# GNN kernel, attention pass: the wait for landed rows on TensorE instead of VectorE, the gating of the one-hots on ScalarE instead of VectorE

## The chip, the cores and the metric

One Trainium2 chip; the kernel runs on one of its cores. The core has five engines that run their own instruction streams and meet through semaphores: TensorE (PE for its matmuls, PEld for its weight loads in the profile), VectorE (DVE), ScalarE (ACT), GpSimd (POOL) and SyncE (SP). The metric is the device time of one execution in microseconds.

## The reference

Four graph layers run over 6250 nodes of 128 features and 106250 edges, each followed by a residual sum and a layer norm. The change lies in the first one, the gated attention:

```python
q = x[dst] @ Wq.T
k = x[src] @ Wk.T
v = x[src] @ Wv.T
logits = jnp.sum(q * k, axis=-1, keepdims=True) / np.sqrt(D)
msg = jax.nn.sigmoid(logits) * v
agg = jax.ops.segment_sum(msg, dst, num_segments=N)
out = agg @ Wo.T + bo
```

The other three (a GAT layer with softmax, a GIN layer, two relational layers) and the node stages between them stay as they are.

## The kernel before

The edges are sorted by destination and cut into 832 tiles of 128. Nodes are cut into 49 blocks of 128. A tile that touches two blocks is worked on once for each, so there are 880 *items* (tile and block); four items make a *unit*, so a pass has 220 units. Before each pass the list `K.numbers` holds, for every item, its block (row `BLOCK_NO`), its slot in the ring of 64 gathered tiles (row `SLOT_NO`) and how many units of four tiles must have landed for it (row `LANDED`). An engine that needs such a number reads it into registers with a TENSOR_LOAD in its own instruction queue.

The attention pass is `attention_items`. The engines run the same loop of steps, each with its stages at a lag written out in `stages(...)`. In step n:

- GpSimd (`gather_tiles`, L719) issues four indirect DMAs per unit of tiles; from the 17th unit on it first waits for `summed`, the semaphore that TensorE raises after the sums of a unit. SyncE (`tell_landed`, L729) turns the DMAs' own semaphores into the count `landed`.
- VectorE does, in this order: the first addition into the accumulator for unit n-4 (`add`, L878, waits for `summed`), the one-hots of unit n (`members`, L752), the second addition, the four `products` of unit n-2 (L813: query row times gathered row), the third addition, the row sums `logits` (L820), the fourth addition, and `gates` of unit n-2 (L825: one-hots times gate).
- TensorE does `turn` of unit n (L841: four transposes of the one-hots, waits for `member_ready`), `queries` of unit n-1 (L849: turned one-hots times the block's rows of `K.own`), and `sums` of unit n-3 (L858: gated one-hots times gathered rows).
- ScalarE does `copy_turned` (L789: transposes from PSUM to SBUF) and, one unit behind it, `sigmoid` (L794).

`queries` begins with `block_numbers` (L699, one TENSOR_LOAD on TensorE), `sums` with `tile_slots` (L734, one). `products` begins with `tile_slots` on VectorE and then with `after_landed` (L741):

```python
def after_landed(eng, K, g, landed, u):
    units = eng.value_load(K.numbers[LANDED:LANDED + 1, bass.ds(u.at(UNIT, UNIT - 1), 1)], min_val=1, max_val=g.tile_units)
    eng.wait_ge(landed, units)
```

That is a TENSOR_LOAD, two register instructions (the second with an assertion of the bounds) and a wait. The GIN and relational passes (`sum_items`, L922) already call `after_landed` on TensorE.

Of the kernel before, what the change touches and what calls it, by code (L numbers as in the profile page):

```python
# [4 lines left out]
P = 128  # L5
# [3 lines left out]
ALU = mybir.AluOpType  # L9
# [13 lines left out]
UNIT = 4  # L23
RING = 4
# [28 lines left out]
def after(eng, sem, u, back=0, per=1, upto=None):  # L53

    value = u.at(per, (upto if upto is not None else per) - back * per)
    if isinstance(value, int) and value <= 0:
        return
    eng.wait_ge(sem, value)  # L58

def pipeline(eng, total, per, longest, step, peel=2):

    full = total // per
    for n in range(peel * per):
        step(Step(n // per, n % per, per))
    with eng.Fori(peel, full) as i:
        for s in range(per):
            step(Step(i, s, per))
    for n in range(full * per, total + longest):  # L70
        step(Step(n // per, n % per, per))

def stages(total, *parts):

    def step(u):
        for lag, stage in parts:
            v = u.back(lag)
            if v.exists(total):
                stage(v)  # L80
    return step
# [615 lines left out]
def block_numbers(nc, engine, K, g, u, units=1):  # L697

    return nc.values_load_multi_w_load_instructions(  # L699
        K.numbers[BLOCK_NO:BLOCK_NO + 1, bass.ds(u.at(UNIT), units * UNIT)], engines=(engine,), min_val=0, max_val=g.blocks - 1,  # L700
        skip_runtime_bounds_check_because="items are numbered within the blocks")[1]
# [22 lines left out]
def tell_landed(sp, g, gathered, landed):  # L724

    slots = TILE_RING // UNIT
    for v in range(g.tile_units):
        sp.wait_ge(gathered[v % slots], (v // slots + 1) * 16 * UNIT)
        sp.sem_inc(landed, 1)  # L729
# [9 lines left out]
# [6 lines that stand above are left out]
def at_slot(K, slot, n):  # L745
    return K.ring[:, bass.ds(slot, 1), 0:n].rearrange("p a d -> p (a d)")

def member(nc, K, u, out=None):

    shape = [P, UNIT, P]
    return nc.vector.tensor_tensor(K.member[:, u.s % RING, :, :] if out is None else out, bcast(K.col[:, :], 1, UNIT),  # L752
                                   K.node[:, bass.ds(u.at(UNIT), UNIT)].unsqueeze(2).broadcast_to(shape), ALU.is_equal)

def attention_items(nc, g, K, x_table):

    with ExitStack() as ctx:
        M = Memory(nc, ctx, K, "attn")
        gathered = [M.sem(f"gathered{s}") for s in range(TILE_RING // UNIT)]  # L760
        landed, member_ready, turned, turned_out = (M.sem(n) for n in ("landed", "member", "turned", "turned_out"))
        query_ready, product_ready, logit_ready, gate_ready = (M.sem(n) for n in ("query", "product", "logit", "gate"))
        gated_ready, summed, added, cleared = (M.sem(n) for n in ("gated", "summed", "added", "cleared"))
        member_b = M.sb("member_b", [P, RING, UNIT, P], BF16)
        member_t = M.sb("member_t", [P, 2, UNIT, P])
        product = M.sb("product", [P, UNIT, P])
        logit, gate = M.sb("logit", [P, 2, UNIT]), M.sb("gate", [P, 2, UNIT])
        gated = M.sb("gated", [P, 2, UNIT, P])
        view = lambda bank: bank[:, :].rearrange("p (k d) -> p k d", k=UNIT)
        turned_view = lambda u: K.bank[u.s % 2][:, :].bitcast(BF16)[:, 0:UNIT * P].rearrange("p (k d) -> p k d", k=UNIT)  # L770
        bank_q, bank_s = K.bank[2:4], K.bank[4:6]
        N = g.units
        opened = M.sem("opened")
        block = ctx.enter_context(nc.Block())

        @block.gpsimd
        def _(pool):
            gather_tiles(nc, pool, K, g, x_table, K.src_tile, gathered, summed, opened)

        @block.sync  # L780
        def _(sp):
            tell_landed(sp, g, gathered, landed)

        @block.scalar
        def _(act):
            def copy_turned(u):
                after(act, turned, u)
                after(act, query_ready, u, 2)
                nc.scalar.copy(member_t[:, u.s % 2, :, :], turned_view(u)).then_inc(turned_out, 1)  # L789

            def sigmoid(u):
                after(act, logit_ready, u)
                after(act, gated_ready, u, 2)
                nc.scalar.activation(gate[:, u.s % 2, :], logit[:, u.s % 2, :], ACT.Sigmoid).then_inc(gate_ready, 1)  # L794

            pipeline(act, N, RING, 3, stages(N, (2, copy_turned), (3, sigmoid)))

        @block.vector
        def _(dve):
            nc.vector.memset(K.acc[:, :, :], 0.0).then_inc(cleared, 1)  # L800

            def members(u):
                after(dve, turned, u, RING)
                after(dve, gated_ready, u, RING)
                member(nc, K, u, member_b[:, u.s, :, :]).then_inc(member_ready, 1)

            def products(u):
                slot = tile_slots(nc, mybir.EngineType.DVE, K, u)
                after_landed(dve, K, g, landed, u)
                after(dve, query_ready, u)  # L810
                after(dve, logit_ready, u, 1)
                for k in range(UNIT):
                    last = nc.vector.tensor_tensor(product[:, k, :], bank_q[u.s % 2][:, k * P:(k + 1) * P],  # L813
                                                   at_slot(K, slot[k], D), ALU.mult)
                last.then_inc(product_ready, 1)

            def logits(u):
                after(dve, product_ready, u)
                after(dve, gate_ready, u, 2)
                nc.vector.tensor_reduce(logit[:, u.s % 2, :], product[:, :, :], AX.X, ALU.add).then_inc(logit_ready, 1)  # L820

            def gates(u):
                after(dve, gate_ready, u)
                after(dve, summed, u, 2)
                nc.vector.tensor_tensor(gated[:, u.s % 2, :, :], member_b[:, u.s, :, :],  # L825
                                        gate[:, u.s % 2, :].unsqueeze(2).broadcast_to([P, UNIT, P]),
                                        ALU.mult).then_inc(gated_ready, 1)

            dve.wait_ge(cleared, 1)

            add = add_sums(nc, dve, K, g, summed, added, bank_s)
            pipeline(dve, N, RING, 4, stages(N, (4, add(0)), (0, members), (4, add(1)), (2, products), (4, add(2)),
                                             (2, logits), (4, add(3)), (2, gates)))

        @block.tensor
        def _(pe):
            def turn(u):
                after(pe, member_ready, u)
                after(pe, turned_out, u, 2)
                for k in range(UNIT):  # L840
                    last = nc.tensor.transpose(turned_view(u)[:, k, :], member_b[:, u.s, k, :], K.ident_b[:, :])  # L841
                last.then_inc(turned, 1)

            def queries(u):
                b = block_numbers(nc, mybir.EngineType.PE, K, g, u)
                after(pe, turned_out, u)
                after(pe, product_ready, u, 2)
                for k in range(UNIT):
                    last = nc.tensor.matmul(bank_q[u.s % 2][:, k * P:(k + 1) * P], member_t[:, u.s % 2, k, :],  # L849
                                            at_block(K.own, b[k], D), start=True, stop=True)  # L850
                last.then_inc(query_ready, 1)

            def sums(u):
                slot = tile_slots(nc, mybir.EngineType.PE, K, u)
                after(pe, gated_ready, u)
                after(pe, added, u, 2, per=UNIT)
                for k in range(UNIT):
                    last = nc.tensor.matmul(bank_s[u.s % 2][:, k * P:(k + 1) * P], gated[:, u.s % 2, k, :],  # L858
                                            at_slot(K, slot[k], D), start=True, stop=True)
                last.then_inc(summed, 1)  # L860

            pipeline(pe, N, RING, 3, stages(N, (0, turn), (1, queries), (3, sums)))
# [954 lines left out]
```

## Time and profile before

| | us |
|---|---|
| median of three runs | 6523.32 (6523.26 to 6528.59) |
| profiled execution, its own time | 6525.71 |
| its span, first to last instruction | 6523.8 |
| one-hots of the attention pass, first to last start | 122.0 to 1306.1 |
| gathers of the attention pass, first to last start | 116.0 to 1245.3 |
| last sums of the attention pass start | 1322.3 |

The span is the time from the first to the last instruction on the core; 1.9 us lie around it. Times in the rows below count from the start of the span. The attention pass takes about 1.2 of the 6.5 ms. "Granted clock" is the share of TensorE's full clock that it was given: 1.00 is 2.4 GHz and 0.50 is 1.2 GHz; it switches between these two, so a mean of 0.74 is about half the time at each. In the timeline, the number in square brackets is the idle time of the engine before a row and what ended it. "issue" stands for time in which the profile sees nothing waited for: there the engine's queue was busy with register or branch instructions, which are not counted as busy. A row of a stretch of time gives its bounds and length, then the busy time (and instructions) of PE, PEld, DVE, ACT and POOL in it, the granted clock, the DMA engines' busy share and GB/s. The rows themselves stand in a section ahead of the prediction.

### The profile page before, as it was taken

Reading aid. Unit: us, or ns where it says so; the run is one execution under the profiler, and the core shown is the slowest. Engines: PE = TensorE matmul, PEld = TensorE weight load, DVE = VectorE, ACT = ScalarE, POOL = GpSimd, SP = SyncE. Lnnn points to the kernel's source line nnn. Section 1 sums busy time; section 2 is a strip of 40 time slices with the busy share of each in tenths; the row PEclk is TensorE's granted clock in tenths of the full one; section 3 lists DMA queues with packets and bytes.
Section 4 is the critical chain, followed back from the end, with each engine's and each line's share of the span. In section 5 each row is a group of like instructions: output and inputs, shape, how many; then the busy total and the mean of one; then the engine's idle time right before and its main releaser. Section 6 shows DMA issues by size and latency. Waiting matters only on the chain. (4 is left out here: it accounts for less than half of the span.)

```text
span 6523.8 us, 96974 instructions
## 1 busy us (share of the span) xinstructions
PE 3252.5 (50%) x16357; PEld 2655.8 (41%) x16358; DVE 3384.0 (52%) x10614; ACT 1022.8 (16%) x4116; POOL 4258.7 (65%) x4707
## 2 busy tenths in 40 slices
PE   4666666694444444403444446744444484444441
PEld 4555555543444444402333334433333343333331
DVE  5666666665666666674333335733333343333334
ACT  1111111133444444410000001400000020000000
POOL 3777777436766666536777775477777707777773
PEclk9777777755666656655555556855555585555555
DMA  2111111101211111111111112311111141111111
GB/s 56 49 48 48 48 48 48 31 17 45 56 50 49 50 49 49 40 34 47 52 53 52 53 53 67 135 53 53 52 53 53 52 162 54 53 53 52 53 53 41
DMA packets 210936, 352.96 MB, mean 54 GB/s; under 512 B 99057, under 2 KB 130820, under 8 KB 210692
## 3 DMA queue, kind: packets, MB, share of 16 engines
q0 software_dynamic: 134656, 279.65, 15.4%
q1 hardware_dynamic: 72332, 69.45, 3.1%
q10 hardware_dynamic: 3704, 1.63, 0.1%
q14 instruction: 216, 1.77, 0.1%
q8 instruction: 28, 0.46, 0.0%
HBM read 289.23 MB, written 61.20 MB: 54 GB/s over the span
## 5 line engine op out<-in xcount | busy, mean ns | idle before, releaser
L922 PE MATMUL bank<-ring,member 128*128 x5280 | 1355.2, 438 | 1977.0 <-SPq L729 1402.3
L878 DVE TENSOR_TENSOR acc<-acc,bank 128x128 f32 x3520 | 1005.0, 286 | 2036.2 <-PE bank L922 1617.0
L922 PEld LDWEIGHTS bank<-ring,member 128*128 128x128 f32 x5280 | 1166.1, 325 | 2165.7 <-issue 2165.7
L719 POOL DMA_INDIRECT ring<-rel_table,rel_tile x1664 | 1571.5, 944 | 667.3 <-issue 503.1
L1012 POOL DMA_INDIRECT ring<-soft_table,row_numbers x880 | 852.3, 969 | 391.0 <-issue 265.6
L719 POOL DMA_INDIRECT ring<-in_x,src_tile x832 | 844.4, 1015 | 290.5 <-issue 266.6
L719 POOL DMA_INDIRECT ring<-gin_table,src_tile x832 | 786.4, 945 | 258.3 <-issue 251.4
L1140 PE MATMUL bank<-ring,member 128*128 128x132 f32 x1760 | 426.4, 417 | 613.2 <-ACT member L1078 477.0
L1140 PEld LDWEIGHTS bank<-ring,member 128*128 128x128 f32 x1760 | 375.3, 311 | 633.6 <-issue 535.2
L752 DVE TENSOR_TENSOR member<-col,node 128x512 f32<-128x512 f32 x660 | 455.0, 690 | 39.7 <-issue 39.5
L849 PE MATMUL bank<-own,attn_member_t 128*128 x1760 | 364.8, 372 | 59.6 <-issue 53.8
L858 PE MATMUL bank<-ring,attn_gated 128*128 x1760 | 350.4, 365 | 7.0 <-DVE attn_gated L825 5.8
L849 PEld LDWEIGHTS bank<-own,attn_member_t 128*128 128x128 f32 x1760 | 310.0, 265 | 104.4 <-issue 104.4
L858 PEld LDWEIGHTS bank<-ring,attn_gated 128*128 128x128 f32 x1760 | 327.7, 278 | 19.7 <-issue 13.0
L813 DVE TENSOR_TENSOR attn_product<-bank,ring 128x128 f32<-128x128 f32 x880 | 194.6, 283 | 233.3 <-SPq L729 179.1
L1267 DVE TENSOR_TENSOR acc<-acc,bank 128x132 f32 x880 | 255.6, 290 | 106.9 <-issue 5.2
L841 PE MATMUL bank<-ident_b,attn_member_b 128*128 128x128 bf16 x880 | 104.0, 252 | 354.5 <-DVE attn_member_b L752 354.5
L1532 POOL TENSOR_TENSOR ring<-ring,affine 128x128 f32<-128x128 f32 x147 | 66.7, 453 | 282.4 <-DVE ring L1483 238.4
L841 PEld LDWEIGHTS bank<-ident_b,attn_member_b 128*128 128x128 bf16 x880 | 58.5, 109 | 404.4 <-DVE attn_member_b L752 273.9
L794 ACT ACTIVATE attn_gate<-attn_logit 128x4 f32<-128x4 f32 x220 | 45.2, 205 | 1021.3 <-DVE attn_logit L820 1021.3
L1368 ACT ACTIVATE rel_nodes_root<-rel_nodes_moments,eps 128x1 f32<-128x1 f32 x49 | 14.4, 295 | 1124.7 <-DVE rel_nodes_moments L1363 1124.7
L1603 ACT COPY rel_nodes_x_t<-bank 128x128 f32<-128x128 f32 x49 | 13.0, 265 | 1109.9 <-PE bank L1654 1109.9
(264 smaller groups left out, 4371.0 us busy)
## 6 DMA issues: line engine op xcount, KB each, us to landing
ring<-rel_table,rel_tile POOLq DMA_INDIRECT x1664, 2.5
rel_table<-gin_nodes_rows SPq DMA_DIRECT2D x49, 512.0 KB, 2.6
rel_table<-rel_nodes_rows SPq DMA_DIRECT2D x49, 512.0 KB, 2.6
ring<-soft_table,row_numbers POOLq DMA_INDIRECT x880
ring<-in_x,src_tile POOLq DMA_INDIRECT x832, 2.5
ring<-gin_table,src_tile POOLq DMA_INDIRECT x832, 2.5
soft_table<-attn_nodes_rows SPq DMA_DIRECT2D x49, 68.0 KB, 1.6
ring<-soft_table SPq DMA_DIRECT2D x49, 64.0 KB, 2.0
```

Of the source, the lines that this page charges most:

```text
L719: pool.indirect_dma_start(out=K.ring[:, at % TILE_RING, 0:D], out_offset=None, in_=table, in_offset=bass.IndirectOffsetOnAxis(ap=index[:, ...
L752: return nc.vector.tensor_tensor(K.member[:, u.s % RING, :, :] if out is None else out, bcast(K.col[:, :], 1, UNIT), K.node[:, bass.ds(u.a ...
L813: last = nc.vector.tensor_tensor(product[:, k, :], bank_q[u.s % 2][:, k * P:(k + 1) * P], at_slot(K, slot[k], D), ALU.mult)
L841: last = nc.tensor.transpose(turned_view(u)[:, k, :], member_b[:, u.s, k, :], K.ident_b[:, :])
L849: last = nc.tensor.matmul(bank_q[u.s % 2][:, k * P:(k + 1) * P], member_t[:, u.s % 2, k, :], at_block(K.own, b[k], D), start=True, stop=True)
L858: last = nc.tensor.matmul(bank_s[u.s % 2][:, k * P:(k + 1) * P], gated[:, u.s % 2, k, :], at_slot(K, slot[k], D), start=True, stop=True)
L878: nc.vector.tensor_tensor(into, into, banks[u.s % 2][:, k * P:(k + 1) * P], ALU.add).then_inc(added, 1)
L922: last = nc.tensor.matmul(banks[u.s % 2][:, k * P:(k + 1) * P], K.member[:, u.s, k, :], at_slot(K, slot[k], D), start=True, stop=True)
L1012: pool.indirect_dma_start(out=K.ring[:, u.s * CHUNK + k, 0:ROW1], out_offset=None, in_=table, in_offset=bass.IndirectOffsetOnAxis(ap=index ...
L1140: last = nc.tensor.matmul(sum_of(j, k), K.member[:, j, k, :], K.ring[:, u.s * CHUNK + j * UNIT + k, 0:W], start=True, stop=True)
L1267: nc.vector.tensor_tensor(into, into, sum_of(j, k), ALU.add).then_inc(added, 1)
L1532: nc.gpsimd.tensor_tensor(o, norm[:, u.s, :], affine[1][:, :], ALU.add).then_inc(j, 1)
```

## The change

Two pieces of VectorE's work in the attention pass go to other engines.

- `after_landed` is no longer called by VectorE's `products` but by TensorE's `queries`, after `block_numbers` and before the wait for the turned one-hots. `queries` of a unit comes one step ahead of the `products` of that unit.
- `gates` is no longer one VectorE instruction over 128x512 but four ScalarE activations over 128x128, each with the gate of its tile as a per-row scale, at ScalarE's lag 3, behind `sigmoid` of the same unit. Its waits (`gate_ready`, `summed` of two units back) and its signal `gated_ready` are the same.

```diff
@@ ScalarE @@
+            def gates(u):
+                after(act, gate_ready, u)
+                after(act, summed, u, 2)
+                for k in range(UNIT):
+                    last = nc.scalar.mul(gated[:, u.s % 2, k, :], member_b[:, u.s, k, :], gate[:, u.s % 2, k:k + 1])
+                last.then_inc(gated_ready, 1)
+
-            pipeline(act, N, RING, 3, stages(N, (2, copy_turned), (3, sigmoid)))
+            pipeline(act, N, RING, 3, stages(N, (2, copy_turned), (3, sigmoid), (3, gates)))
@@ VectorE @@
             def products(u):
                 slot = tile_slots(nc, mybir.EngineType.DVE, K, u)
-                after_landed(dve, K, g, landed, u)
                 after(dve, query_ready, u)
                 after(dve, logit_ready, u, 1)
...
-            def gates(u):
-                after(dve, gate_ready, u)
-                after(dve, summed, u, 2)
-                nc.vector.tensor_tensor(gated[:, u.s % 2, :, :], member_b[:, u.s, :, :],
-                                        gate[:, u.s % 2, :].unsqueeze(2).broadcast_to([P, UNIT, P]),
-                                        ALU.mult).then_inc(gated_ready, 1)
-
...
             pipeline(dve, N, RING, 4, stages(N, (4, add(0)), (0, members), (4, add(1)), (2, products), (4, add(2)),
-                                             (2, logits), (4, add(3)), (2, gates)))
+                                             (2, logits), (4, add(3))))
@@ TensorE @@
             def queries(u):
                 b = block_numbers(nc, mybir.EngineType.PE, K, g, u)
+                after_landed(pe, K, g, landed, u)
                 after(pe, turned_out, u)
                 after(pe, product_ready, u, 2)
```

TensorE's queue, inside the loop, from the transposes of one step to the sums of the same step, before the change. ISA is a register instruction. The names in brackets are those of the semaphores' first owners: order_scattered0 is `member_ready` here, attn_product is `product_ready`, order_opened is `turned_out`, attn_added is `added`, attn_gated is `gated_ready`.

```order
L841 MATMUL bank<-ident_b,attn_member_b 128x128 [waits order_opened,order_scattered0]
L841 MATMUL bank<-ident_b,attn_member_b 128x128 x3
L699 TENSOR_LOAD numbers
L849 ISA [waits attn_product,order_opened]
L849 MATMUL bank<-own,attn_member_t 128x128
...
L734 TENSOR_LOAD numbers
L858 ISA [waits attn_added,attn_gated]
L858 MATMUL bank<-ring,attn_gated 128x128
```

The same place after it (the transposes are L840 now; order_reloaded is `landed`):

```order
L840 MATMUL bank<-ident_b,attn_member_b 128x128 [waits order_opened,order_scattered0]
L840 MATMUL bank<-ident_b,attn_member_b 128x128 x3
L699 TENSOR_LOAD numbers
L741 TENSOR_LOAD numbers
L741 ISA x2
L849 ISA [waits attn_product,order_opened,order_reloaded]
L849 MATMUL bank<-own,attn_member_t 128x128
...
L734 TENSOR_LOAD numbers
L858 ISA [waits attn_added,attn_gated]
L858 MATMUL bank<-ring,attn_gated 128x128
```

A load, two register instructions and a third wait now stand between the transposes and the queries; the queue does not come to any of them before the transposes, which wait for the one-hots, have been issued.

VectorE's queue, inside the loop, around the products and the last addition of a step; rows with - are only before, rows with + only after:

```order
 L734 TENSOR_LOAD numbers
-L741 TENSOR_LOAD numbers
-L741 ISA x2
...
+L819 ISA
+L819 TENSOR_TENSOR attn_product<-bank,ring 128x128
...
+L826 TENSOR_REDUCE attn_logit<-attn_product 128x4
 L878 ISA
 L878 TENSOR_TENSOR acc<-acc,bank 128x128
-L825 TENSOR_TENSOR attn_gated<-attn_member_b,attn_gate 128x512
 L699 TENSOR_LOAD numbers
```

The load of `LANDED` and the gating are gone from it; everything else keeps its order.

## Rows read from the trace of the kernel before

**Rows 1.** Line L752: count, ns min/median/max, first and last start us.

```profile
L752 DVE TENSOR_TENSOR attn_member_b<-col,node x220: 683/692/694, 122.0 to 1306.1; 128x512 bf16<-128x512 f32 x110
```

**Rows 2.** VectorE by line, 100 to 1340: count, busy us, mean ns, idle before.

```profile
L878 DVE TENSOR_TENSOR acc<-acc,bank 128x128 f32 x880 | 247.2, 281 | 131.7 <-PE bank L858 99.8 <-issue 30.5
L813 DVE TENSOR_TENSOR attn_product<-bank,ring 128x128 f32<-128x128 f32 x880 | 194.6, 283 | 233.3 <-SPq L729 179.1 <-issue 51.7 <-PE bank L849 2.5
```

**Rows 3.** Line L878: what ended its idle time (us, times).

```profile
  PE bank L858: 99.8, 141
```

**Rows 4.** Timeline of one step: start, duration, instructions, idle before.

```profile
202.99 0.69 DVE L752 TENSOR_TENSOR attn_member_b<-col,node 128x512 bf16<-128x512 f32 x1
...
203.74 0.40 PE L841 MATMUL bank<-ident_b,attn_member_b 128*128 128x128 bf16 x4 [1.19 <-DVE attn_member_b L752]
...
204.44 1.15 PE L849 MATMUL bank<-own,attn_member_t 128*128 x8 [0.30 <-issue]
204.93 0.88 DVE L813 TENSOR_TENSOR attn_product<-bank,ring 128x128 f32<-128x128 f32 x4 [1.05 <-issue]
...
205.64 1.15 PE L858 MATMUL bank<-ring,attn_gated 128*128 x8
...
206.88 0.69 DVE L825 TENSOR_TENSOR attn_gated<-attn_member_b,attn_gate 128x512 f32<-128x512 bf16 x1
207.78 0.29 DVE L878 TENSOR_TENSOR acc<-acc,bank 128x128 f32 x1 [0.21 <-issue]
```

**Rows 5.** Four stretches: busy time of each engine and the granted clock.

```profile
203.00:208.00 5.00, 2.70 (x20) 2.16 (x20) 3.67 (x11) 0.72 (x2) 3.78 (x5) 1.00 0.19 52
922.60:928.20 5.60, 4.38 (x20) 3.83 (x20) 3.67 (x11) 0.72 (x2) 4.11 (x4) 0.50 0.16 47
100.00:1330.00 1230.00, 804.31 (x4483) 691.00 (x4483) 832.43 (x2449) 171.75 (x466) 850.95 (x855) 0.74 0.16 45
...
3000.00:4000.00 1000.00, 435.94 (x1697) 375.12 (x1696) 377.89 (x1061) 0.00 (x0) 755.90 (x802) 0.51 0.18 53
```

**Rows 6.** Timeline of another step, columns of rows 4.

```profile
922.59 0.69 DVE L752 TENSOR_TENSOR attn_member_b<-col,node 128x512 bf16<-128x512 f32 x1
...
923.34 0.60 PE L841 MATMUL bank<-ident_b,attn_member_b 128*128 128x128 bf16 x4 [1.19 <-DVE attn_member_b L752]
...
924.04 2.07 PE L849 MATMUL bank<-own,attn_member_t 128*128 x8
...
925.90 1.91 PE L858 MATMUL bank<-ring,attn_gated 128*128 x8
...
927.96 0.29 DVE L878 TENSOR_TENSOR acc<-acc,bank 128x128 f32 x1 [0.80 <-PE bank L858]
928.25 0.69 DVE L752 TENSOR_TENSOR attn_member_b<-col,node 128x512 bf16<-128x512 f32 x1
```

**Rows 7.** Timeline: one-hots at both ends of a step with the loop's branch.

```profile
219.14 0.69 DVE L752 TENSOR_TENSOR attn_member_b<-col,node 128x512 bf16<-128x512 f32 x1
...
225.21 0.69 DVE L752 TENSOR_TENSOR attn_member_b<-col,node 128x512 bf16<-128x512 f32 x1
```

**Rows 8.** ScalarE by line, 100 to 1340, columns of rows 2.

```profile
L789 ACT CAST attn_member_t<-bank 128x512 f32<-128x512 bf16 x220 | 128.7, 585 | 19.9 <-issue 10.0 <-PE bank L841 9.9
L794 ACT ACTIVATE attn_gate<-attn_logit 128x4 f32<-128x4 f32 x220 | 45.2, 205 | 1021.3 <-DVE attn_logit L820 1021.3
```

**Rows 9.** Line L741 on TensorE's queue, columns of rows 1.

```profile
L741 PEldq FUSED_REGOPS  x1296: 46/151/165, 2971.5 to 6424.4; - x186
L741 PEldq TENSOR_LOAD <-numbers x660: 477/481/494, 2970.9 to 6423.8; - x165
L741 PEldq SEQ_ASSERT  x660: 22/23/26, 2971.7 to 6424.6; - x165
```

**Rows 10.** Line L734 on TensorE's queue, columns of rows 1.

```profile
L734 PEldq TENSOR_LOAD <-numbers x880: 327/499/508, 130.8 to 6423.1; - x176
```

**Rows 11.** The page: the gathers of this pass, columns of rows 2.

```profile
L719 POOL DMA_INDIRECT ring<-in_x,src_tile x832 | 844.4, 1015 | 290.5 <-issue 266.6
```

## The prediction

> **What bounds the attention pass now.** The change touches one pass, so the question is what sets the length of one of its 220 steps. The one-hots of a step, one VectorE instruction each, start between 122.0 and 1306.1 [rows 1], so a step takes (1306.1 - 122.0) / 219 = 5.41 us on average. Three readings answer what it is made of.
>
> First VectorE's lines in the pass [rows 2]. They show idle time before two of its operations: 233.3 us before the products, put down mostly to SyncE's landing count, and 131.7 us before the additions, of which 99.8 us are put down to TensorE's sums, on 141 occasions [rows 3]. The first is misread by its name: in the timeline the idle time before the products is 1.05 us, with "issue" beside it [rows 4], and 233.3 / 220 = 1.06 us, so it is the same in every step. A real wait for DMAs would vary. It is the queue time of the two register loads ahead of the products, `tile_slots` and `after_landed`. Landings hold nobody up.
>
> Second, two steps in the timeline. In the one at 203 us TensorE has its full clock [rows 4, 5]. Its sums end at 205.64 + 1.15 = 206.79, but the next step's first addition starts only at 207.78, after VectorE's gating (to 207.57) and its register load. Here VectorE's own queue is the bound: 207.78 + 0.29 - 202.99 = 5.08 us from one-hots to one-hots. In the one at 922 us the clock is half [rows 5, 6]. The sums end at 925.90 + 1.91 = 927.81 and the addition follows at 927.96, released by them. The step takes 928.25 - 922.59 = 5.66 us.
>
> Third, what closes that second kind of step. It is a ring through two engines: one-hots (VectorE) release the transposes (TensorE), behind which in TensorE's own order come queries and sums, whose end releases the first addition (VectorE), behind which in VectorE's order come the next one-hots. In numbers at half clock [rows 6]: one-hots 0.69, to the transposes 0.06, transposes to queries 924.04 - 923.34 = 0.70, queries to sums 1.86, sums 1.91, to the addition 0.15, addition to one-hots 0.29: sum 5.66, the whole step. At full clock the same ring is 0.69 + 0.06 + 0.70 + 1.20 + 1.15 + 0.15 + 0.29 = 4.24 us [rows 4], under VectorE's 5.08. So **about 141 steps of 220 are set by the ring and 79 by VectorE**. Every fourth step has the loop's branch in it; at half clock that one is 225.21 - 219.14 = 6.07 us [rows 7], so the mean at half clock is (3 x 5.66 + 6.07) / 4 = 5.76.
>
> **What comes off VectorE.** The gating is 0.69 us of VectorE's queue, and the `LANDED` chain most of the 1.05 us of idle time before the products (the slot load, under way while an addition runs, stays). Taking 0.69 and some 0.9 off 5.08 leaves 3.5 us. That is a gain only where VectorE is the bound, and there only down to the ring: 5.08 to 4.24 if nothing else changed.
>
> **What goes onto ScalarE.** Four activations over 128x128 in each step. None like them is in this pass; one over 128x4 takes 205 ns and the cast over 128x512 takes 585 ns [rows 8], so each lies between these, near 0.3, and four take 1.2 us (0.8 to 2.3). With the cast and the sigmoid ScalarE is then busy 2.0 us of a step, 3.1 at most, under the ring. On the path: the gating of a unit begins when the row sums are done and the sigmoid has run, and the sums of that unit come in the next step of TensorE behind transposes and queries. In the step at 203 us the products start at 204.93; with the `LANDED` chain gone they start near 204.0, the gate is ready near 205.9, the gated one-hots near 207.1, and their sums are due in TensorE after 209.5. Behind the four activations in ScalarE's order is the next `copy_turned`, due for the queries a step later; it ends near 207.7 and is needed after 209. I cost this move at nothing; its cover is 1.5 us at least.
>
> **What goes onto TensorE.** This is the term that decides. The transposes wait for the one-hots, and TensorE's queue is issued in order, so `block_numbers`, which stands behind them, starts only then: this is the "issue" gap of 0.30 us between transposes and queries [rows 4], part of the fixed 0.70. The `LANDED` load, its two register instructions, its assertion and the wait stand in the same place, so they lie in the ring, fully, in every step. TensorE shows them in the later passes: load 481 ns, the long register instruction 151, the short one 46, assertion 23 [rows 9], 0.70 us without the gaps between instructions. With the gaps: the last `tile_slots` load of the program starts at 6423.1 and takes 0.50 [rows 10], the assertion behind it starts at 6424.6 [rows 9], so the chain adds about 0.9 to 1.0, and the third wait about 0.1. I take **1.0 us**. Low end 0.55 (a load of 327 ns, the shortest [rows 10], and no gaps), high end 1.1. A gain is excluded, since nothing is taken from TensorE. Queued behind it are the queries and the sums of two units earlier; the first addition, and with it the one-hots, wait for those.
>
> The landing wait itself is satisfied: the gathers take 844.4 us and 266.6 us of issue between them for 832 [rows 11], 1.34 each and 5.3 a unit, and are opened by the sums of four units back, so it has over a step in hand before the queries ask. At the very start a few us may be lost, as TensorE asks one step earlier.
>
> **The sum.** A ring-bound step becomes 1.0 longer. A VectorE-bound one becomes the ring: 4.24 + 1.0 = 5.24 instead of 5.08. At unchanged clock: 141 x 1.0 + 79 x 0.16 = 154 us. But the clock will not stay. Averaged over the branch, a step is about 5.34 at full clock and 6.76 at half. Over the pass the granted clock is 0.74, about half the time at each level; in the GIN pass, where each group of matmuls waits for its tiles, it is 0.51 [rows 5]. I take this, as the mean of gaps and work is nearer to the slow step. Then 220 x (6.55 - 5.41) = **+251 us**. All slow gives 220 x (6.76 - 5.41) = +297. The profiled execution's span is 6523.8 and 1.9 lie around it: 6525.7 + 251 = 6776.7; it stands 2.4 above the median of the runs, so the forecast is **6774 us**.
>
> The Trainium skill ("TensorE: Matmul & The Clock Gate", section "A second HAM failure mode: psum-queue depth-cycling") says that TensorE, idling often for short times between groups of matmuls, swings between its two clocks and loses throughput; the pass's mean of 0.74 made of 1.00 and 0.50 agrees [rows 5]. Without any effect on the clock the sum would be the +154 above.
>
> **Rivals.** (A) *The ring with the clock as it is*: +128 to +154, 6665 us. For it: the density of matmuls falls only from 20 in 5.41 us to 20 in about 6. Against it: the swing already stands between the two levels, where little tips it. Chance 0.20.
>
> (B) *VectorE is the bound, and relieving it pays*: VectorE has the largest sum of work and queue time, 5.08 of the 5.41. Its 1.6 us would go and the gathers would be next: 844.4 + 266.6 = 1111 us [rows 11] from their first start at 116.0; they end at 1227 and the last sums start four short steps later, near 1243, instead of at 1322.3. That is -79: 6444 us. It decides if TensorE's register chain is hidden behind queued matmuls, that is, if the transposes no longer wait for one-hots. Against it are the 141 waits for the sums [rows 3] and the closed sum of 5.66 [rows 6]. The Trainium skill ("Perfetto Trace Analysis", section "Optimizing Scalar/DVE Operations") advises moving work to ScalarE if VectorE is saturated; by VectorE's 79 steps that holds for a third of them. Chance 0.07.
>
> (C) *The chain costs only its low end*, 0.55: 141 x 0.55 - 79 x (5.08 - 4.79) = +55, at unchanged clock: 6578 us. Chance 0.06.
>
> (D) *A new wait*: the landing count, asked a step earlier and with the sums behind it, is late in every step and so delays the gathers that the sums open. One microsecond a step on top gives +470, 6990 us. Against it is the slack above. Chance 0.04.
>
> The forecast itself (clock 0.50 to 0.62) has 0.63, and its own range is 6710 to 6825. That holds most of it; with (A) and part of (C) the range 6600 to 6835 should hold the time 8 times in 10. A change of 0.2% is about what a measurement of this kernel can tell from none. Faster has (B)'s 0.07, the same a 0.02 out of (C), slower the rest, 0.91.
>
> **What would show it.** In the changed profile: the idle time before the products on VectorE falls from 1.05 to some 0.1 us; queries start about 1.7 us after the transposes instead of 0.70; nearly all 220 first additions wait for TensorE's sums instead of 141; VectorE's busy share in the pass falls, and it idles between the last addition and the next first one; a half-clock step is near 6.7; the granted clock of the pass is under 0.65; the gathers' last start moves out by 200 us or more. It would be wrong if queries still followed transposes by 0.7, or if ScalarE's gating were what the sums wait for, or if the granted clock rose.

## The result, and the profile after

| | us |
|---|---|
| before, median | 6525.8 |
| after, median | 6770.2 (6768.8 to 6773.4) |
| ratio after / before | 1.0374, 95% interval 1.0357 to 1.0390 |
| span of the profiled execution after | 6771.6 |

The change makes the kernel 244 us slower; 6774 was forecast. The whole difference lies in the attention pass. Its one-hots, the rows that answer to [rows 1]:

```profile
L752 DVE TENSOR_TENSOR attn_member_b<-col,node x220: 684/692/745, 121.7 to 1546.5; 128x512 bf16<-128x512 f32 x110
```

(1546.5 - 121.7) / 219 = 6.51 us a step instead of 5.41, and 220 x 1.10 = 242 us. VectorE by line, 100 to 1600, columns as in [rows 2]:

```profile
L878 DVE TENSOR_TENSOR acc<-acc,bank 128x128 f32 x880 | 247.2, 281 | 751.4 <-PE bank L858 749.8 <-DVE acc L878 0.4
L819 DVE TENSOR_TENSOR attn_product<-bank,ring 128x128 f32<-128x128 f32 x880 | 194.6, 283 | 23.2 <-PE bank L849 3.7 <-issue 0.8
```

and what ended the idle time before the additions, to be held against [rows 3]:

```profile
  PE bank L858: 749.8, 218
```

The idle time before the products is gone (233.3 us before, 23.2 now, 0.11 us a step), and the idle time before the additions has grown from 131.7 to 751.4. VectorE was relieved and now waits for TensorE's sums in 218 of 220 steps. This is one step in the timeline (ScalarE, GpSimd and weight loads left out), next to [rows 6]:

```profile
206.93 0.69 DVE L752 TENSOR_TENSOR attn_member_b<-col,node 128x512 bf16<-128x512 f32 x1
...
207.68 0.61 PE L840 MATMUL bank<-ident_b,attn_member_b 128*128 128x128 bf16 x4 [1.11 <-DVE attn_member_b L752]
...
209.35 2.07 PE L849 MATMUL bank<-own,attn_member_t 128*128 x8 [1.07 <-DVE attn_product L819]
...
211.21 1.92 PE L858 MATMUL bank<-ring,attn_gated 128*128 x8
213.27 0.29 DVE L878 TENSOR_TENSOR acc<-acc,bank 128x128 f32 x1 [3.50 <-PE bank L858]
213.57 0.69 DVE L752 TENSOR_TENSOR attn_member_b<-col,node 128x512 bf16<-128x512 f32 x1
```

From transposes to queries it is 209.35 - 207.68 = 1.67 us, where it was 0.70. The rest of the ring is as it was, and the step is 6.64. The idle time of 1.07 us ahead of the queries is put down to `DVE attn_product`; the products of two units earlier had long been done, so this name is no better than `SPq L729` was before: the engine stood in its own register loads. They are now on TensorE's queue in this pass as well (line L741, all passes):

```profile
L741 PEldq FUSED_REGOPS  x1728: 46/151/165, 124.0 to 6671.8; - x192
L741 PEldq TENSOR_LOAD <-numbers x880: 477/481/498, 123.5 to 6671.3; - x176
```

ScalarE by line, and the gathers on the page:

```profile
L800 ACT ACTIVATE attn_gated<-attn_member_b,attn_gate 128x128 f32<-128x128 bf16 x880 | 281.0, 390 | 7.1
```

```profile
L719 POOL DMA_INDIRECT ring<-in_x,src_tile x832 | 820.5, 986 | 540.6 <-PE bank L858 333.5
```

The gating costs ScalarE 281.0 / 880 = 0.32 us of busy time a tile (one activation takes 390 ns, and four in a row overlap), and TensorE's sums waited for it once, 2.2 us. GpSimd now waits 333.5 us for sums, as the ring of 64 slots empties more slowly; its last gather starts at 1471.4 us instead of 1245.3. The clock over the pass, beside the pass before [rows 5]:

```profile
100.00:1570.00 1470.00, 944.30 (x4482) 822.21 (x4480) 679.55 (x2228) 437.24 (x1347) 827.03 (x855) 0.58 0.13 37
```

0.58 instead of 0.74, with the same 20 matmul records in each step.

### The profile page after: what moved, and what is told of

The parts are those of the page before. It is cut to its first block and busy times, and to the rows that moved or that the text cites. A ratio compares the mean times of both kernels' runs of the same rounds, so it can differ in the third digit from the quotient of the medians.

```text
span 6771.6 us, 97635 instructions
## 1 busy us (share of the span) xinstructions
PE 3376.5 (50%) x16357; PEld 2777.9 (41%) x16358; DVE 3232.0 (48%) x10394; ACT 1291.7 (19%) x4996; POOL 4240.4 (63%) x4707
## 3 DMA queue, kind: packets, MB, share of 16 engines
q14 instruction: 227, 1.86, 0.1%
## 5 line engine op out<-in xcount | busy, mean ns | idle before, releaser
L878 DVE TENSOR_TENSOR acc<-acc,bank 128x128 f32 x3520 | 1005.2, 286 | 2655.7 <-PE bank L922 1616.4
L719 POOL DMA_INDIRECT ring<-in_x,src_tile x832 | 820.5, 986 | 540.6 <-PE bank L858 333.5
L849 PE MATMUL bank<-own,attn_member_t 128*128 x1760 | 434.4, 425 | 250.6 <-DVE attn_product L819 244.9
L849 PEld LDWEIGHTS bank<-own,attn_member_t 128*128 128x128 f32 x1760 | 371.5, 312 | 302.7 <-issue 302.7
L752 DVE TENSOR_TENSOR member<-col,node 128x512 f32<-128x512 f32 x660 | 455.2, 690 | 44.4 <-issue 44.2
L858 PE MATMUL bank<-ring,attn_gated 128*128 x1760 | 415.6, 416 | 5.0 <-ACT attn_gated L800 2.2
L858 PEld LDWEIGHTS bank<-ring,attn_gated 128*128 128x128 f32 x1760 | 394.5, 328 | 8.1 <-issue 7.3
L800 ACT ACTIVATE attn_gated<-attn_member_b,attn_gate 128x128 f32<-128x128 bf16 x880 | 281.0, 390 | 7.1
L840 PE MATMUL bank<-ident_b,attn_member_b 128*128 128x128 bf16 x880 | 121.3, 285 | 265.2 <-DVE attn_member_b L752 265.2
```

The source lines that it names most:

```text
L719: pool.indirect_dma_start(out=K.ring[:, at % TILE_RING, 0:D], out_offset=None, in_=table, in_offset=bass.IndirectOffsetOnAxis(ap=index[:, ...
L800: last = nc.scalar.mul(gated[:, u.s % 2, k, :], member_b[:, u.s, k, :], gate[:, u.s % 2, k:k + 1])
L878: nc.vector.tensor_tensor(into, into, banks[u.s % 2][:, k * P:(k + 1) * P], ALU.add).then_inc(added, 1)
```

## The experiments

Every run has its own runs of the kernel before beside it on the same chip; their medians lie between 6524.6 and 6531.2.

**One half of the change at a time.** First the gating alone on ScalarE. The edit, against the changed kernel:

```diff
@@ TensorE, queries @@
-                after_landed(pe, K, g, landed, u)
@@ VectorE, products @@
                 slot = tile_slots(nc, mybir.EngineType.DVE, K, u)
+                after_landed(dve, K, g, landed, u)
```

> Only the gating moves to ScalarE; the LANDED chain and its wait stay on VectorE. Ring theory: TensorE's queue is as before, so the ring stays 4.24 us at full clock and 5.76 at half; VectorE's own step falls from 5.08 to about 4.45, still over the ring at full clock. With the clock about half the time at each level a step is 1 / (0.5 / 4.5 + 0.5 / 5.76) = 5.05 us instead of 5.41: faster than before by some 70 us, near 6455, transposes to queries still 0.70 us. Rival (the gating on ScalarE is what makes the change slow, since four activations of 0.32 us stand ahead of the next copy of the transposes): slower than before, toward 6770.

Measured: 6452.4 us, ratio 0.9883 (0.9866 to 0.9899). VectorE in the stretch 150 to 1250:

```profile
L878 DVE TENSOR_TENSOR acc<-acc,bank 128x128 f32 x862 | 242.1, 281 | 215.2 <-PE bank L858 200.7 <-DVE acc L878 13.8
L820 DVE TENSOR_TENSOR attn_product<-bank,ring 128x128 f32<-128x128 f32 x860 | 190.1, 283 | 233.4 <-issue 232.3 <-SPq L729 1.0
```

The 1.06 us before the products is still there, this time named "issue", and the kernel is 77 us faster than before. The gating on ScalarE is a gain, and the loss comes from the other half. Now that half alone:

```diff
@@ against the kernel before: VectorE, products @@
-                after_landed(dve, K, g, landed, u)
@@ TensorE, queries @@
                 b = block_numbers(nc, mybir.EngineType.PE, K, g, u)
+                after_landed(pe, K, g, landed, u)
```

> Only the LANDED chain and its wait move to TensorE; the gating stays on VectorE. Ring theory: the ring gets its whole 0.95 us, and VectorE's own step (about 4.1 us) stays under it, so the time is that of the full change, 6770 within 15 us, with a granted clock near 0.58 in the pass. Rival (gating on ScalarE carries the loss): near or below the kernel before, since VectorE loses some 0.9 us of queue time.

Measured: 6774.1 us, ratio 1.0377 (1.0360 to 1.0394). Within 4 us this is the full change. With the chain in the ring, VectorE has time to spare, and taking the gating off it brings nothing.

**Is it the wait or the load?** The number is loaded twice, waited for once:

```diff
                 b = block_numbers(nc, mybir.EngineType.PE, K, g, u)
+                pe.value_load(K.numbers[LANDED:LANDED + 1, bass.ds(u.at(UNIT, UNIT - 1), 1)], min_val=1, max_val=g.tile_units)
                 after_landed(pe, K, g, landed, u)
```

> The full change, with the LANDED number loaded twice on TensorE, the second time with the wait (the computation is the same). Ring theory: one more load, two register instructions and an assertion, 0.85 to 0.95 us, in every one of 220 steps, so +190 to +230 us over the changed kernel (the clock has little left to fall from 0.57): near 6975, transposes to queries 2.55 us. Rival (it is the wait for the landing itself, not the load, that costs): no change from 6770.

Measured: 6909.3 us, 139 more than the changed kernel, not 190 to 230. Line L752 and the transposes and queries of one step:

```profile
L752 DVE TENSOR_TENSOR attn_member_b<-col,node x220: 680/692/694, 121.3 to 1682.3; 128x512 bf16<-128x512 f32 x110
```

```profile
1158.45 0.40 PE L840 MATMUL bank<-ident_b,attn_member_b 128*128 128x128 bf16 x4 [1.19 <-DVE attn_member_b L752]
...
1160.76 1.91 PE L850 MATMUL bank<-own,attn_member_t 128*128 x8 [1.91 <-issue]
```

The mean step is 7.13 us, 0.62 longer than 6.51, and transposes to queries is 2.31 instead of 1.67, 0.64 longer. The granted clock differs too (0.63 here, 0.57 there, shown further down), so this close an agreement is partly chance; that a longer chain lengthens every step is shown. What I had wrong is the price of a second load. Line L741 on TensorE's queue, inside the pass alone (124 to 1690):

```profile
L741 PEldq TENSOR_LOAD <-numbers x220: 303/312/319, 123.9 to 1688.5; - x110
```

Directly behind another load of the same number it takes 312 ns in place of 481, and there is no further wait. A load with no wait behind it costs time as well: the landing is not what is paid for.

**Taking the chain out of the ring, on the same engine.** Both loads and the wait stand ahead of the transposes:

```diff
+            registers = {}
+
+            def numbers(u):
+                registers[0] = block_numbers(nc, mybir.EngineType.PE, K, g, u)
+                after_landed(pe, K, g, landed, u)
+
             def queries(u):
-                b = block_numbers(nc, mybir.EngineType.PE, K, g, u)
-                after_landed(pe, K, g, landed, u)
+                b = registers[0]
                 after(pe, turned_out, u)
...
-            pipeline(pe, N, RING, 3, stages(N, (0, turn), (1, queries), (3, sums)))
+            pipeline(pe, N, RING, 3, stages(N, (1, numbers), (0, turn), (1, queries), (3, sums)))
```

> The full change, but TensorE loads both the block numbers and LANDED, and waits for the landing, ahead of the transposes of its step instead of behind them. Ring theory: these instructions then run while the sums are under way or while TensorE waits for the one-hots, so the ring loses the chain of 0.95 us and about 0.4 of the 0.70 as well: 3.85 us at full clock, 5.35 at half. VectorE needs 3.5, the gathers 5.0 to 5.3 a unit, so a step is about 5.15: 6465 us, faster than both kernels. Rival (the wait for landings on TensorE costs by itself, or the loads are slow wherever they stand): 6650 to 6770.

Measured: 6404.6 us, ratio 0.9810 (0.9794 to 0.9827): 366 us under the changed kernel and 125 under the one before, some 60 better than expected. A step at full clock in the timeline:

```profile
744.51 0.69 DVE L752 TENSOR_TENSOR attn_member_b<-col,node 128x512 bf16<-128x512 f32 x1
...
745.26 0.40 PE L840 MATMUL bank<-ident_b,attn_member_b 128*128 128x128 bf16 x4 [1.19 <-DVE attn_member_b L752]
...
745.49 1.13 PE L854 MATMUL bank<-own,attn_member_t 128*128 x8
...
748.44 0.69 DVE L752 TENSOR_TENSOR attn_member_b<-col,node 128x512 bf16<-128x512 f32 x1
```

The queries follow the transposes by 0.23 us and the step is 3.93. Such steps mix with long ones, in which TensorE waits for landings. Its waits, 150 to 1150 (us, times, longest), and the gathers:

```profile
PE bank L840 <- SPq L729: 211.2, 102, 2.6
```

```profile
L719 POOL DMA_INDIRECT ring<-in_x,src_tile x832: 940/945/1309, 115.2 to 1181.8; - x167
```

The gathers' first and last starts are 1067 us apart, the mean step is 4.83, and the last gather starts at 1181.8, 3 us behind the last one-hots (1178.7): GpSimd is now the bound.

**The wait on a third engine.** In place of TensorE, ScalarE loads and waits, ahead of its copy of the transposes:

```diff
@@ TensorE, queries @@
-                after_landed(pe, K, g, landed, u)
@@ ScalarE, copy_turned @@
+                after_landed(act, K, g, landed, u)
                 after(act, turned, u)
```

> The full change, but the LANDED chain and its wait stand on ScalarE, ahead of its copy of the transposes, instead of on TensorE; products and sums are still behind it through the copy and the queries. Ring theory: the chain lies in neither VectorE's nor TensorE's queue, ScalarE has it beside other work (2.0 us of work and 1 us of chain in a step of 5), and the ring is the one before, 4.24 us at full clock and 5.76 at half, with VectorE at 3.5. A step is 4.9 to 5.2 us: 6410 to 6480, faster than the kernel with the gating alone moved (6452) or equal to it. Rival (on ScalarE the chain delays the copy, which the queries wait for): 6600 or more.

Measured: 6467.7 us, ratio 0.9904 (0.9887 to 0.9920), in the expected range, though no better than the gating alone (6452.4). Its profile shows why VectorE's further relief brings nothing. What ended the idle time before its additions (us, times):

```profile
  PE bank L858: 437.2, 219
```

With the gating alone moved, the additions had waited for TensorE's sums 209.3 us on 166 occasions; with the chain gone too it is 437.2 us on 219. What VectorE is spared before the products (238.7 us of idle time there, now 23.9) it waits before the additions, since the ring through TensorE sets nearly every step. With the block numbers ahead of the transposes as well:

> As the run with the wait on ScalarE, and TensorE loads its block numbers ahead of the transposes. Ring theory: the ring is 3.85 us at full clock, as in the run with both loads ahead on TensorE; that one already waited for landings 104 times and its gathers took 811.7 us plus 254 us of issue, so the gathers are the bound in both: 6395 to 6415, the same as 6404.6. Rival (TensorE's landing wait holds up the transposes and so costs something of its own): under 6390.

Measured: 6418.5 us, ratio 0.9831 (0.9814 to 0.9847): 14 us over the run with both loads ahead on TensorE and 3.5 over the expected range. Taking the landing wait off TensorE gains nothing, so the rival is out. Of the 14 us, 9 are in the gathers (820.8 us busy against 811.7), and 2 lie between the chips of the two runs.

**The clock.** Three more matmuls a step fill TensorE's gap in the changed kernel:

```diff
                 last.then_inc(turned, 1)
+                for k in range(3):
+                    nc.tensor.matmul(K.bank[6][:, 0:P], K.ident[:, :], K.ones[:, :], start=True, stop=True)
```

> The changed kernel with three more matmuls of 128x128 in each step on TensorE, between the transposes and the register loads, whose result nobody reads (the output is the same). They lie in the 1.6 us gap and give the engine more to do there. Theory of the clock term (the step is 6.51 us because the granted clock in the pass fell from 0.74 to 0.58; the ring at full clock is 5.2): granted clock above 0.9, a step near 5.3 us, 6510 us. Rival (the clock follows something else, or the fall in clock costs little): 6770 or above, by up to 0.4 us a step where the three matmuls outlast the gap at half clock.

Measured: 6609.0 us, 161 less than the changed kernel although TensorE does more. The stretch 150 to 1200, and two successive one-hots:

```profile
150.00:1200.00 1050.00, 707.73 (x4700) 613.25 (x4701) 547.17 (x1809) 352.96 (x1086) 713.53 (x724) 0.88 0.16 45
```

```profile
700.04 0.69 DVE L752 TENSOR_TENSOR attn_member_b<-col,node 128x512 bf16<-128x512 f32 x1
...
705.27 0.69 DVE L752 TENSOR_TENSOR attn_member_b<-col,node 128x512 bf16<-128x512 f32 x1
```

5.23 us for a step of the changed ring at full clock, where 5.24 was predicted. The clock theory had the direction and 161 of the expected 260 us; the rival, 6770 or above, is out. The clock rose to 0.88, not above 0.9, and what is missing lies in the steps that still fall to half clock. The steps come in two kinds, about three in five between 5.0 and 5.8 us and nearly all others between 6.2 and 6.8. One of the slow kind:

```profile
909.38 0.40 PE L840 MATMUL bank<-ident_b,attn_member_b 128*128 128x128 bf16 x4 [1.19 <-DVE attn_member_b L752]
909.61 0.89 PE L843 MATMUL bank<-ones,ident 128*128 128x128 f32 x6
911.11 1.86 PE L851 MATMUL bank<-own,attn_member_t 128*128 x8 [0.61 <-DVE attn_product L819]
912.76 1.91 PE L860 MATMUL bank<-ring,attn_gated 128*128 x8
```

Transposes and filler (L843) run at full clock, queries and sums mostly at half, 1.86 and 1.91 us in place of 1.15. The filler itself does not lengthen the ring: transposes to queries is 1.73 us, near the 1.67 without it.

**The ring in the kernel before.** Only the block numbers' load goes ahead of the transposes, everything else as before:

> The kernel before with only TensorE's load of the block numbers moved ahead of the transposes. Ring theory: the ring loses about 0.43 us (transposes to queries 0.27 instead of 0.70), which counts in the steps that the ring sets, 141 of 220, and not in those that VectorE sets: 40 to 60 us less, 6470 to 6490. Rival (VectorE's work bounds every step, the waits for sums are incidental): no change, 6529 within 10.

Measured: 6478.5 us, ratio 0.9918 (0.9902 to 0.9935): 53 us, where 141 x 0.43 would be 61 at most.

**What bounds the best version.** The gating goes back to VectorE, the rest stays as in the 6404.6 us kernel:

> The LANDED chain, its wait and the block numbers on TensorE ahead of the transposes, as in the 6404.6 us run, but the gating back on VectorE. VectorE's own step is then 5.08 less some 0.95, 4.1 us, still under the gathers' 4.85 of that run. Gather theory (the 6404.6 us run is bounded by GpSimd, not by VectorE or TensorE): the same time, 6400 to 6425, the gating's place does not matter. Rival (VectorE's relief by the gating counts there too): 6440 or more.

Measured: 6448.7 us, ratio 0.9877 (0.9860 to 0.9893), as the rival had it. But VectorE is not the bound. The gathers, here and in the 6404.6 us run:

```profile
L719 POOL DMA_INDIRECT ring<-in_x,src_tile x832 | 851.1, 1023 | 260.0 <-issue 245.0 <-PE bank L863 15.0
```

```profile
L719 POOL DMA_INDIRECT ring<-in_x,src_tile x832 | 811.7, 976 | 260.3 <-issue 254.0 <-PE bank L863 6.3
```

39.4 of the 44 us are in the gathers themselves, which became 47 ns longer: the rival had the number, not the reason. And with the filler matmuls in the 6404.6 us kernel:

> The 6404.6 us kernel with three unread matmuls a step behind the transposes, to lift TensorE's clock. Gather theory: granted clock from 0.82 to above 0.9 in the pass, and the time the same, 6395 to 6425, since GpSimd issues no faster. Rival (its half-clock steps of 6.2 us are lost time): faster by 30 us or more, 6375.

Measured: 6424.6 us, ratio 0.9842 (0.9825 to 0.9858), at a granted clock of 0.91 in the pass instead of 0.84 (150 to 1150). A faster TensorE buys nothing; the gathers took 835.1 us there, 23 more, which is about the 20 us lost.

Why a gather's length varies shows in the kernel before, in its timeline:

```profile
216.62 0.94 POOL L719 DMA_INDIRECT ring<-in_x,src_tile  x1 [0.30 <-issue]
...
217.46 0.69 DVE L825 TENSOR_TENSOR attn_gated<-attn_member_b,attn_gate 128x512 f32<-128x512 bf16 x1
217.86 1.11 POOL L719 DMA_INDIRECT ring<-in_x,src_tile  x1 [0.30 <-issue]
...
219.14 0.69 DVE L752 TENSOR_TENSOR attn_member_b<-col,node 128x512 bf16<-128x512 f32 x1
219.28 1.37 POOL L719 DMA_INDIRECT ring<-in_x,src_tile  x1 [0.30 <-issue]
```

A gather that starts during VectorE's gating or one-hots runs longer, by 0.12 us less than they still have to run: 218.15 - 217.86 = 0.29 left and 0.17 longer than 0.94; 219.83 - 219.28 = 0.55 left and 0.43 longer. In the 6404.6 us run's timeline from 150 to 1150, the 170 gathers that start during the one-hots take 1.09 us in the mean and all others 0.94, among them 159 that start during products. In the run with the filler it is 158 gathers with a mean of 1.22 us: they fall earlier into the one-hots, with 0.42 us of them left in the mean against 0.28. The last experiment removes this for the one-hots:

```diff
@@ VectorE, members; against the 6404.6 us kernel @@
-                member(nc, K, u, member_b[:, u.s, :, :]).then_inc(member_ready, 1)
+                for k in range(UNIT):
+                    last = nc.vector.tensor_scalar(member_b[:, u.s, k, :], K.col[:, :], K.node[:, bass.ds(u.at(UNIT, k), 1)],
+                                                   None, ALU.is_equal)
+                last.then_inc(member_ready, 1)
```

> The 6404.6 us kernel with the one-hots of a unit made by four VectorE instructions that compare the column numbers with a per-row scalar, instead of one instruction that reads two tensors from SBUF (the values are the same). In the traces a gather that starts while the one-hot instruction or VectorE's gating runs takes up to 0.4 us longer than 0.945 us, one that starts beside products, row sums or additions does not. Theory (the instruction with two tensor inputs in SBUF holds GpSimd up): the gathers' mean falls from 976 ns toward 950, and as they bound the pass, the time falls by 15 to 30 us: 6375 to 6390. Rival (any VectorE write of one-hots holds them up, whatever its inputs): mean 976 or more, 6400 to 6430.

Measured: 6376.7 us, ratio 0.9773 (0.9757 to 0.9789), the fastest of all, 28 us under 6404.6 (23 if each is taken against the kernel before on its own chip).

```profile
L719 POOL DMA_INDIRECT ring<-in_x,src_tile x832 | 787.6, 947 | 261.6 <-issue 251.1 <-PE bank L866 10.5
```

24.1 us came out of the gathers' own time. That is not because the one-hots became shorter: the four instructions take 0.88 us together where the one took 0.69, and as many gathers start during them (165), with a mean of 0.955 us and none above 1.04 in the stretch 150 to 1150. The two forms also differ in their shape, 128x128 against 128x512, which no run takes apart from the number of inputs; for the inputs speaks that the row sums, whose one input is 128x512, lengthen no gather (182 that start during them in the kernel before take 0.94 us). The Trainium skill ("SBUF — State Buffer", section "Who interferes with whom") says that a VectorE instruction with two SBUF inputs contends with a GpSimd instruction that reads SBUF, and that one with at most one SBUF input does not, outside the modes in which it takes both port pairs; the 947 ns against 976 agree.

## Why the prediction was right, point by point

- **The ring** of one-hots, transposes, queries, sums and first addition sets the steps: shown. In the kernel before, shortening it by the block numbers' load gives 53 us; in the changed kernel, lengthening it by a second load of 0.64 us gives 0.62 us a step; the additions wait for sums 218 times.
- **The chain's 1.0 us**: measured 1.67 - 0.70 = 0.97. The full-clock step of the new ring, 5.24 predicted, is 5.23 in the filler run. It is the load and its register instructions, not the landing: a second load without a wait costs 0.64, and in the 6404.6 us run the same wait stands on TensorE ahead of the transposes, where moving it to ScalarE gains nothing (6418.5).
- **The gating on ScalarE at nothing**: 0.32 us a tile, near the 0.3 taken, and with the gating left on VectorE and only the chain moved the time is the same (6774.1). Its cover held.
- **Off VectorE**: the idle time before the products went to 0.11, as said, and brought nothing, as the ring is longer.
- **The loop's branch** was mis-sized. I added the 0.41 us of a half-clock step with the branch to the new ring. In the changed kernel such a step is shorter:

```profile
1107.28 0.69 DVE L752 TENSOR_TENSOR attn_member_b<-col,node 128x512 bf16<-128x512 f32 x1
...
1108.11 0.61 PE L840 MATMUL bank<-ident_b,attn_member_b 128*128 128x128 bf16 x4 [1.27 <-DVE attn_member_b L752]
...
1114.10 0.69 DVE L752 TENSOR_TENSOR attn_member_b<-col,node 128x512 bf16<-128x512 f32 x1
```

  6.82 instead of the 7.07 implied: 0.18 over the 6.64 of a plain step. Most of the difference lies between the end of the one-hots and the transposes, 1108.11 - 1107.97 = 0.14 us here. In the step of [rows 7] the transposes start at 220.16, 0.33 after the one-hots' end. Why that part shrank is not shown.
- **The clock**: 0.56 was taken, the pass shows 0.58. The effect is shown (filling the gap gives 161 us back), but the argument that led to the number is not. I had it that more idle time in a step takes the clock down, with the GIN pass as the far end. The run with two loads has more idle time than the changed kernel and a higher clock, in the stretches 150 to 1250 and 150 to 1300:

```profile
150.00:1250.00 1100.00, 635.75 (x3060) 563.36 (x3058) 461.86 (x1527) 298.50 (x918) 600.89 (x609) 0.63 0.13 36
```

```profile
150.00:1300.00 1150.00, 740.25 (x3503) 648.11 (x3504) 531.02 (x1755) 341.39 (x1051) 689.60 (x700) 0.57 0.14 40
```

  So the hit on 0.56 was partly luck; how the clock follows the rhythm of a step stays open.
- **The formula for the mean step** was wrong in form. It counts 12% of the time as whole steps at full clock, 5.34 us long. No such step occurs: of 217 steps read from the timeline after, one takes 5.75 us, one 8.31 and all others 6.11 to 6.88. The clock changes within a step, as here, with queries at full clock and sums at half:

```profile
621.65 0.40 PE L840 MATMUL bank<-ident_b,attn_member_b 128*128 128x128 bf16 x4 [1.19 <-DVE attn_member_b L752]
623.30 1.15 PE L849 MATMUL bank<-own,attn_member_t 128*128 x8 [1.25 <-DVE attn_product L819]
624.58 2.07 PE L858 MATMUL bank<-ring,attn_gated 128*128 x8
```

  With the measured values, 0.58 for the clock and (3 x 6.64 + 6.82) / 4 = 6.69 at half clock, the formula gives 1 / (0.16 / 5.34 + 0.84 / 6.69) = 6.43 us, 0.08 under the measured 6.51. This error and those of branch and clock cancel in part, so that 6774 comes within 4 us of 6770.2 is luck; that the chain's 0.97 us lies in the ring and that the lower clock adds to it is shown.
- **The rivals.** (A), the clock as it was, gives 6665; the measured time is 105 above it. (B), VectorE as the bound, did not occur, but its condition can be set: with the chain out of the ring, ahead of the transposes, the kernel comes to 6404.6, 40 under the 6444 that it was priced at. Its next bound, the gathers, was right; their price was not, since with the gating off VectorE they take 811.7 us instead of the 844.4 that it held fixed. The 6452 and 6468 us of the runs with the chain on VectorE or ScalarE are near 6444 by accident, as there the last gathers start some 55 us before the last one-hots and so are not the bound. The Trainium skill's advice to move work to ScalarE ("Perfetto Trace Analysis", "Optimizing Scalar/DVE Operations") holds for the gating alone: -77 us. (C) and (D) did not occur; TensorE's waits for landings in the changed kernel are 4.8 us in all, on 3 occasions.

## What to carry to other kernels

A wait is seldom alone: count the register loads that come with it, and ask on each engine what they are queued behind. Here, behind an instruction that itself waits for another engine, they were on the path in full; ahead of it they were free, which is the difference between 6770 and 6405 us with the same instructions. And an equal idle time in every step, whatever name the profile gives its releaser, points to the engine's own queue and not to a transfer.

## What the runs showed of the hardware that I had not expected

- VectorE instructions with two SBUF tensor inputs lengthen the indirect gathers that GpSimd starts meanwhile. The mean of a gather is 1023 ns with one-hots and gating on VectorE (in the run with the loads ahead), 976 with the one-hots alone, 947 with neither in that form; where GpSimd bounds the pass, the kernel becomes 44 and 28 us faster with the two steps (46 and 23 against the kernel before on the same chip).
- Three matmuls of work that nobody reads made a kernel 161 us faster (6770.2 to 6609.0), as the granted clock in the pass rose from 0.57 to 0.88. In the kernel bounded by the gathers they cost 20 us.
- A register load directly behind another of the same number is shorter, 312 ns against 481: it adds 0.64 us with its register instructions, where the first adds 0.97 with its wait.
- More idle time in a step need not mean a lower granted clock: it was 0.57 at 6.5 us a step and 0.63 at 7.1 with the same matmuls. And the clock changes within a step, between the queries and the sums.
